# Last phase of a transformer kernel: row statistics one sample ahead, normalised rows as VectorE's first work of a visit

### Which function is being tuned?

```python
def _layernorm(x, axis=-1, eps=1e-05):
    m = jnp.mean(x, axis=axis, keepdims=True)
    v = jnp.var(x, axis=axis, keepdims=True)
    return (x - m) / jnp.sqrt(v + eps)
...
gate = jnp.einsum('bsd,hd->bsh', x, wg)
up = jnp.einsum('bsd,hd->bsh', x, wu)
h = jax.nn.silu(gate) * up
return jnp.einsum('bsh,dh->bsd', h, wd)
...
x = x + _L1_ffn_ref(_layernorm(x, axis=-1), L1_ffn_w_gate, L1_ffn_w_up, L1_ffn_w_down)
```

### What was edited?

The row statistics of a sample are taken at the end of the visit before (those of sample 0 ahead of all visits), and `z` is written at the start of its visit, ahead of the three gate and up multiplications. The loop of every engine ends one visit earlier, with that visit written out.

```diff
-    FULL = (3, BATCH)
+    FULL = (3, BATCH - 1)
...
-        step(BATCH)
-        step(BATCH + 1)
+        for n in range(FULL[1], BATCH + 2):
+            step(n)
...
+        def row_stats(m):
+            if later(m):
+                dve.wait_ge(z_ready, m)
+            for t in range(TILES):
+                mm = ve.bn_stats(bst[:, t, :], y_tile(m, t))
+            mm.then_inc(stats_ready, 1)
+            dve.wait_ge(stats_ready, m + 1)
+            dve.nop(nofuse=True)
+            for t in range(TILES):
+                mm = ve.bn_aggr(mv[:, t, :], bst[:, t, :])
+            mm.then_inc(mv_ready, 1)
+
+        def normalise_rows(m):
+            dve.wait_ge(rstd_ready, m + 1)
+            if later(m):
+                dve.wait_ge(zt_done, m)
+            for t in range(TILES):
+                mm = ve.tensor_scalar(z[:, t, :], y_tile(m, t), mv[:, t, 0:1], rstd[:, t:t + 1],
+                                      ALU.subtract, ALU.mult)
+            mm.then_inc(z_ready, 1)
+
         def step(n):
             m = n - 1
             if on(n):
-                for t in range(TILES):
-                    mm = ve.bn_stats(bst[:, t, :], y_tile(n, t))
-                mm.then_inc(stats_ready, 1)
-                dve.wait_ge(stats_ready, n + 1)
-                dve.nop(nofuse=True)
-                for t in range(TILES):
-                    mm = ve.bn_aggr(mv[:, t, :], bst[:, t, :])
-                mm.then_inc(mv_ready, 1)
+                normalise_rows(n)
             if on(m):
                 for i in range(GROUPS):
                     dve.wait_ge(up_done, GROUPS * m + i + 1)
                     dve.wait_ge(silu_done, GROUPS * m + i + 1)
                     rows = hid[:, 2 * i:2 * i + 2, :].rearrange("p f s -> p (f s)")
                     ve.tensor_tensor(rows, ps_up[i][:], rows, ALU.mult).then_inc(h_ready, 1)
-            if on(n):
-                dve.wait_ge(rstd_ready, n + 1)
-                if later(n):
-                    dve.wait_ge(zt_done, n)
-                for t in range(TILES):
-                    mm = ve.tensor_scalar(z[:, t, :], y_tile(n, t), mv[:, t, 0:1], rstd[:, t:t + 1],
-                                          ALU.subtract, ALU.mult)
-                mm.then_inc(z_ready, 1)
...
+            if on(n + 1):
+                row_stats(n + 1)
+
+        row_stats(0)
         steps(dve, step)
```

### What does the profiler show before the change?

The page is one execution under the profiler, slowest core; times in us unless marked ns, Lnnn a source line. Parts: engine busy times, 40 slices in busy tenths (PEclk is TensorE's granted clock), DMA queues, the critical chain, the costliest instruction groups (busy, mean ns, idle before and its releaser), DMA issues. The chain is left out here.

```text
span 3429.6 us, 94606 instructions
## 1 busy us (share of the span) xinstructions
PE 3222.5 (94%) x30208; PEld 2758.7 (80%) x30208; DVE 2793.9 (81%) x8934; ACT 2520.9 (74%) x6928; POOL 2257.1 (66%) x2027
## 2 busy tenths in 40 slices
PE   6996699999999999999999999999999999869978
PEld 5774588888888888888888888888888888757768
DVE  6995488888888888888888888888888888569944
ACT  6884577777778777777778777787777778559942
POOL 6764655589765797667975579855788665256520
PEclk9998899999999999999999999999999999979999
DMA  2100000011000110000100001100010000020000
GB/s 69 50 31 26 17 9 9 4 35 39 21 9 4 32 41 22 5 8 26 41 28 5 8 22 41 30 6 8 22 41 28 8 5 4 3 72 20 11 5 22
DMA packets 37289, 76.00 MB, mean 22 GB/s; under 512 B 6096, under 2 KB 14496, under 8 KB 36896
## 3 DMA queue, kind: packets, MB, share of 16 engines
q0 software_dynamic: 12144, 40.66, 4.4%
q1 hardware_dynamic: 25008, 33.72, 2.9%
HBM read 54.46 MB, written 4.19 MB: 17 GB/s over the span
## 5 line engine op out<-in xcount | busy, mean ns | idle before, releaser
L668 ACT ACTIVATE probs<-probs,nbias,qsc 128x128 f32<-128x128 f32 x1536 | 740.6, 485 | 122.6 <-DVE nbias L461 121.8
L834 POOL TENSOR_TENSOR qk_tok<-qk_tok,rot_tmp 128x512 f32<-128x512 f32 x384 | 495.7, 1291 | 383.3 <-DVE rot_tmp L508 380.8
L827 POOL TENSOR_TENSOR probs<-probs,rinv 128x512 f32<-128x512 f32 x384 | 434.1, 1131 | 226.7 <-DVE rinv L445 226.7
L256 PE MATMUL ps_mm<-wh,xth 128*128 128x512 f32 x1152 | 484.7, 421 | 30.5 <-DVE rot_tmp L508 25.8
L258 PE MATMUL ps_mm<-wh,xtl 128*128 128x512 f32 x1152 | 456.5, 396 | 0.0
L257 PE MATMUL ps_mm<-wl,xth 128*128 128x512 f32 x1152 | 455.8, 396 | 0.0
L455 DVE CUSTOM_DVE_ANT_0 probs<-ps_sim,mask 128x128 f32<-128x128 f32 x1536 | 352.0, 284 | 62.5 <-PE ps_pt L393 38.6
L688 ACT ACTIVATE squares<-ps_mm 128x512 f32<-128x512 f32 x384 | 229.9, 599 | 151.6 <-PE ps_mm L258 120.8
L256 PE MATMUL ps_mm<-xnh,wh 128*114 128x256 f32 x1152 | 331.6, 288 | 5.6 <-DVE xnl L550 2.6
L258 PE MATMUL ps_mm<-xnh,wl 128*114 128x256 f32 x1152 | 324.5, 282 | 0.0
L257 PE MATMUL ps_mm<-xnl,wh 128*114 128x256 f32 x1152 | 323.9, 281 | 0.0
(11 more groups left out here) (262 smaller groups left out, 10174.7 us busy)
## 6 DMA issues: line engine op xcount, KB each, us to landing
raw<-in_stack_w POOLq DMA_DIRECT2D x98, 256.0 KB, 3.0
ycur<-y SPq DMA_DIRECT2D x48, 256.0 KB, 2.3
raw<-in_stack_w POOLq DMA_DIRECT2D x33, 228.0 KB, 2.9
a_raw<-in_stack_w POOLq DMA_DIRECT2D x16, 256.0 KB, 3.0
shifted<-y SPq DMA_DIRECT2D x48, 56.0 KB, 1.9
c_raw_int<-in_ffn_w POOLq DMA_DIRECT2D x9, 256.0 KB, 3.1
y<-in_x SPq DMA_DIRECT2D x8, 256.0 KB, 2.7
a_c_in_tile<-in_ctx SPq DMA_DIRECT2D x8, 256.0 KB, 2.9
```

Source lines behind the costliest of these rows:

```text
L256: pe.matmul(out, lhs_h, rhs_h, start=start, stop=False, **kw)
L668: mm = sc.activation(probs[:, r % 2, c, :], probs[:, r % 2, c, :], ACT.Exp, bias=nbias[:, r, c:c + 1], scale=qsc[:, p, c:c + 1], accum_out ...
L827: gp.tensor_tensor(probs[:, r % 2], probs[:, r % 2], rinv[:, r, :].unsqueeze(2).broadcast_to([P, BLOCKS, P]), ALU.mult).then_inc(normed, 1)
L834: gp.tensor_tensor(qk_tok[:, which, t, :], qk_tok[:, which, t, :], rot_tmp[:], ALU.add).then_inc(qk_rotated, 1)
```

### How fast was the old version?

| what | value |
|---|---|
| median of 3 runs | 3431.55 us (3429.42 to 3436.63) |
| profiled execution | 3431.39 us, its span 3429.6 us |
| TensorE matmuls busy over the span | 3222.5 us (94%) |
| VectorE busy over the span | 2793.9 us (81%) |
| last phase, first row statistics to the end of the span | 3297.0 to 3429.6 us |
| granted TensorE clock, 3347 to 3362 us (one visit and a little) | 1.00 |
| busy in the same 15 us: TensorE, VectorE, ScalarE, GpSimd | 13.57, 6.88, 3.94, 0.88 us |

### What was expected?

The prediction took TensorE to set the time in the last phase. From 3431.5 us it subtracted 10.5 us, about 1.5 us in each of seven visits, giving 3421 us, with a range of 3416 to 3426 us.

### What happened to the run time?

The kernel needs nearly the same time, 0.41% less.

| | before | after |
|---|---|---|
| median | 3432.15 us (6 runs, 3428.87 to 3436.63) | 3417.55 us (6 runs, 3416.03 to 3422.4) |
| ratio, 95% interval | | 0.9959 (0.9946 to 0.9972) |
| profiled execution, its span | 3431.39 us, 3429.6 us | 3417.74 us, 3416.1 us |

A forecast was written before the change was run, and what follows sets the result against it.

The forecast's parts named there:

- The wait for `z` goes in seven visits, 1.5 us each, 10.5 us: Last phase, between last up and turning matmuls: TensorE's wait for `z` goes, about 1.5 us in seven visits, 10.5 us.
- `z` is ready over 2 us early, and the first two products can move back: Visit's head: `z` written over 2 us before TensorE asks; first two multiplications follow it, their readers come a visit later.
- the way the change could fail: Visit's head: VectorE waits for GpSimd; an answer over 4 us later loses 0.5 us in seven visits, giving 3435 us.
- `zTl` keeps its 3.09 us to spare: After the turning matmuls: `zTl` still has 3.09 us to spare before the down product ends.
- One visit more outside the loop costs nothing: Loop's end: writing one more visit outside the loop costs nothing that the rows show.
- All else stays as it is: sum 10.5 us, 3421 us: Whole kernel: first visit's 5.7 us wait and all before the last phase stay; 3431.5 less 10.5 gives 3421 us.

### Why was the prediction right, and what its sum left out?

The main cause of the measured gain: before the change TensorE stood still between the last up matmul of a visit and the turning of the next sample's normalised rows `z`, because VectorE wrote `z` only after the third product, which needs that last up matmul. It waited 1.43 us in each of seven visits; after the change that wait was gone in all seven. The last phase, measured from the first turning matmuls to the last output addition, took 125.80 us before and 111.74 us after. In the kernel before with `z` alone moved ahead of the third product it took 111.82 us, and the kernel 0.9961 of the time before. In the changed kernel with `z` put back behind the third product it took 125.64 us, and the kernel 1.0002 of that time. The statistics moved only in the source: in VectorE's list they follow the low parts of the visit before in both kernels.

- *The wait for `z` goes in seven visits, 1.5 us each, 10.5 us.* Right, and slightly small. The distance from the last up matmul to the turning fell from 1.70 to 0.12 us, 1.58 us per visit and 11.1 us in seven; the four turning matmuls ran a little closer to what follows them too, 0.06 us a visit. That makes 11.5 us. The profile's idle of 1.43 us is less than the distance that can be saved, since a matmul's shown length of 0.28 us includes a modelled end that the next would overlap.
- *`z` is ready over 2 us early, and the first two products can move back.* Right: in a visit of the loop `z` was done 2.3 us before TensorE came to it, and no new wait of TensorE appeared in the last phase. VectorE did stand still at the head of the visit until GpSimd had answered, which the prediction named as the way the change could fail if the answer came over 4 us later; VectorE stood for 1.29 us.
- *`zTl` keeps its 3.09 us to spare.* Right for the loop's visits: VectorE still waits 3.08 or 3.09 us for the down product after it. In visits 0 and 1 there is no down product, and TensorE waits 1.40 us for `zTl`, before and after alike; that wait enters below.
- *One visit more outside the loop costs nothing.* Right: the changed kernel with `z` put back had that visit written out too, and took 1.0002 of the time before.
- *All else stays as it is: sum 10.5 us, 3421 us.* This step missed: the last phase became 14.06 us shorter, and the median 14.6 us. The measured 3417.55 us lay within the range only because the range reached 5 us below the sum. The missing term is TensorE's clock in visit 2, 1.6 us: the 72 gate and up matmuls there took 9.78 us from the first start to the last before, 8.17 us after. In visit 1 there is no down product between the turning and the next gate products, so the wait for `z` was followed, four matmuls later, by a wait of 1.4 us for `zTl`, and the clock then fell from 2.4 to 1.2 GHz for about 3.4 us; some 15 matmuls in a row started 0.21 us apart instead of 0.12. With the wait put back in visit 1 alone the last phase grew by 3.38 us and the mean granted clock was 0.60 to 0.63 there; with it gone in visit 1 alone, and kept in visits 2 to 7, the last phase was 3.10 us shorter than before and the clock was 1.00 there. So the low clock needs the wait in visit 1. That it also needs the wait for `zTl` right behind is argued from visits 2 to 7, where a down product follows the turning and the clock stayed at 1.00; no run changed that alone. The profile before showed a mean clock of 0.89 from 3317 to 3332 us, and the prediction, worked out from a later visit at 1.00, had no term for it. The Trainium skill, TensorE: Matmul & The Clock Gate, section "What's actually happening", says that "the default state is throttled, and activity releases the throttle"; this trace agrees, for after the two pauses the clock was at its lower level, and as matmuls went on it rose again (before the change they were 0.12 us apart again from 3320.6 us).
- *(No step of the prediction.)* A further 0.9 us is visits 3, 5 and 7, whose gate and up matmuls ran 0.1136 us apart instead of 0.118 (8.06 instead of 8.36 us each). With the terms of the wait and of the clock: 11.5 + 1.6 + 0.9 = 14.0 us. What sets this pace was not found; it is no effect of the change that any run here isolates.

### What carries over to other kernels?

When an engine works through its list in order, look at what stands ahead of the one result that the bottleneck waits for: here moving one 0.72 us instruction ahead of a 0.69 us one freed 1.6 us a visit without doing less work. Write that list down across the end of a visit, too: taking the statistics at the end of one visit instead of at the start of the next left them where they were, and the lines for it were not needed. A short wait can cost more than its length where a second one follows close behind, as here 1.6 us more: look at TensorE's granted clock right after each. And a sum made from one visit of the loop misses what only the first visits do.

### What did the runs show of the hardware?

- Two waits of TensorE of 1.43 and 1.40 us with four small matmuls between them were followed by the lower clock for about 3.4 us in all three profiles that had both (mean granted clock 0.58 to 0.67 over stretches of 2 and 2.5 us, matmuls 0.21 us apart). A wait of 1.43 us with the turning matmuls and then a down product behind it never was (visits 2 to 7 of the kernel before, 1.00 from 3321 to 3415 us), nor was the wait of 1.40 us alone (after the change, 1.00). By the Trainium skill, TensorE: Matmul & The Clock Gate, section "Wait — 56ns, not 53.3ns?", a matmul of N columns at the lower clock starts N / 1.2 GHz after the one before, which for 256 columns is an estimate of 0.213 us; the measured 0.21 us agrees.
- At a granted clock of 1.00 the same gate and up matmuls ran at two paces, constant within a visit. ScalarE's silus follow each 24th matmul, so their distance shows it, here in visits 3 and 4 of the kernel after:

```profile
3332.93 0.60 ACT L1768 ACTIVATE f_hid<-f_ps_gate 128x512 f32<-128x512 f32 x1 [1.96 <-PE f_ps_gate L1654]
3335.65 0.60 ACT L1768 ACTIVATE f_hid<-f_ps_gate 128x512 f32<-128x512 f32 x1 [2.12 <-PE f_ps_gate L1654]
...
3345.93 0.60 ACT L1768 ACTIVATE f_hid<-f_ps_gate 128x512 f32<-128x512 f32 x1 [1.81 <-PE f_ps_gate L1654]
3348.76 0.60 ACT L1768 ACTIVATE f_hid<-f_ps_gate 128x512 f32<-128x512 f32 x1 [2.23 <-PE f_ps_gate L1654]
```

2.72 us and 2.83 us for 24 matmuls, 0.1133 and 0.1179 us each. In the kernels without waits for `z` in visits 2 to 7 the two paces took turns from visit 3 on; in those with waits the slower one ruled. The Trainium skill, TensorE: Matmul & The Clock Gate, section "Wait — 56ns, not 53.3ns?", gives N / 2.4 GHz plus about 2.5 ns at the higher clock, an estimate of 0.109 us for 256 columns; the trace has 4 to 9 ns more, and here the measurement decides. The cause stays open.
